# Matmuls without a reader in TensorE's pauses of a two-layer decoder

### Which function is being tuned?

```python
x = x + rglru_both_ways(layernorm(x), ...)        # gelu, 9 weights of 256x256, two linear scans
x = x + cross_attention(layernorm(x), ctx, ctx)   # 16 heads of 16, per batch 256 queries x 256 keys
x = x + swiglu(layernorm(x))                      # 256 -> 768 -> 256
x = x + state_space(layernorm(x))                 # s = s @ A.T + u @ B per token
x = x + masked_cross_attention(layernorm(x), ctx) # 16 heads, key mask
x = x + quantised_ffn(layernorm(x))               # 256 -> 1024 -> 256

# quantised_ffn: each of its two linears quantises its input to int8 by the
# 99.5% quantile of |input| over the whole tensor, and its weights to -1, 0, 1:
amax = max(quantile(abs(x), 0.995), 1e-5); s = 127 / amax
xq = clip(round(x * s), -128, 127) / s
gamma = mean(abs(w)) + 1e-5; wq = clip(round(w / gamma), -1, 1) * gamma
out = xq @ wq.T
```

### Which lines change?

Two helpers issue matmuls into PSUM banks whose values nobody reads: `keep_warm(k, bank)`, k times 128 columns of bfloat16 ones against ones, and `keep_busy(k, bank)`, k times 512 columns of the bfloat16 weights of the last sublayer. They are put into TensorE's stream before waits: 70 and 20 ahead of the first normalisation's transposes, 4 in each P1 job of batch 0, 8, 16 and 10 in the OT, XT and PJ jobs that close an attention, 8 before the last transposes, and 3 to 12 at each wait of both searches and of the rounding after them. Nothing is removed, and no other engine's stream changes.

```diff
--- before.py
+++ after.py
@@ -1202,6 +1202,20 @@
                                                 start=(k == 0), stop=(k == nk - 1))
                 last.then_inc(done, 1)
 
+            def keep_busy(k, bank=0):
+
+                for _ in range(k):
+                    nc.tensor.matmul(ps[:, bank, :], ones_b[:, :], w1b[:, 0:512], start=True, stop=True)
+
+            def keep_warm(k, bank):
+
+                for _ in range(k):
+                    nc.tensor.matmul(ps[:, bank, 0:P], ones_b[:, :], ones_b[:, :], start=True, stop=True)
+
+            pe.wait_ge(consts_set, 4)
+            keep_warm(70, 7)
+            pe.wait_ge(ln_aggr, 1)
+            keep_warm(20, 7)
             pe.wait_ge(ident_loaded, 16)
             for kind, g in LN0_ORDER:
                 if kind == "T":
@@ -1257,6 +1271,7 @@
 
                     pe.wait_ge(s[job[0] + "_done"], ORDER[job][2] + 1)
 
+                closing = False
                 for job in jobs:
                     _, bank, _, before, ring = ORDER[job]
                     kind, b, h = job
@@ -1269,7 +1284,15 @@
                     if kind in ("P1", "P2"):
                         rows_ = slice(HP * (h % 4), HP * (h % 4) + HP)
                         q, k = A["q"][rows_, h // 4, b * S:(b + 1) * S], A["k"][h // 4][rows_, b * S:(b + 1) * S]
+                    if (b, h) == (NB - 1, HG - 1) and kind == "O":
+                        closing = True
+                    elif kind == "O":
+                        closing = False
+                    elif closing and kind in ("OT", "XT", "PJ"):
+                        keep_warm({"OT": 8 * (h == 0), "XT": 16, "PJ": 10}[kind], 3)
                     if kind == "P1":
+                        if n == 0 and b == 0:
+                            keep_warm(4, 3)
                         for qt in range(2):
                             last = nc.tensor.matmul(ps[:, bank, qt * S:(qt + 1) * S], q[:, qt * P:(qt + 1) * P], k, start=True, stop=True)
                     elif kind == "P2":
@@ -1459,6 +1482,9 @@
 
             for g in range(NG):
                 pe.wait_ge(resid[4], NB)
+                if g == NG - 1:
+                    pe.wait_ge(wtern_step, 6)
+                    keep_busy(8, 7)
                 pe.wait_ge(h5_step, 2 * (g + 1))
                 transposes(5, g, h5)
             pe.wait_ge(h5_done, NG)
@@ -1477,19 +1503,26 @@
                     last.then_inc(s["counted"], 1)
 
                 q = s
+                if n:
+                    keep_busy(6)
                 pe.wait_ge(q["parts"], 1)
                 nc.tensor.matmul(ps[:, 4, 0:1], ones_f[:, :], part[:, 0:1], start=True, stop=True).then_inc(q["summed"], 1)
                 for rnd in range(n + 1):
+                    keep_busy(10 if n else 7)
                     pe.wait_ge(q["parts"], rnd + 2)
                     pe.wait_ge(q["act_parts"], 2 * rnd + 2)
                     nc.tensor.matmul(ps[:, 4, 0:NTHR], ones_f[:, :], part[:, 0:NTHR], start=True, stop=True).then_inc(q["summed"], 1)
                 if n == 0:
+                    keep_busy(7)
                     pe.wait_ge(q["parts"], 3)
                     nc.tensor.matmul(ps[:, 5, :], ones_b[:, :], fine_hits, start=True, stop=True).then_inc(q["summed"], 1)
+                    keep_busy(6)
                     pe.wait_ge(q["parts"], 4)
                     nc.tensor.matmul(ps[:, 6, :], ones_f[:, :], spread_top, start=True, stop=True).then_inc(q["summed"], 1)
                 pe.wait_ge(q["parts"], 4 if n else 5)
                 nc.tensor.matmul(ps[:, 7, 0:1], ones_f[:, :], k_all if n else part[:, 0:1], start=True, stop=True).then_inc(q["summed"], 1)
+                if n == 0:
+                    keep_busy(3)
                 pe.wait_ge(q["flag_set"], 1)
                 overflow = pe.value_load(flag[0:1, 0:1], min_val=0, max_val=P)
                 with pe.If(overflow != 0):
@@ -1498,9 +1531,15 @@
                     pe.wait_ge(s["parts"], 5 if n else 6)
                     nc.tensor.matmul(ps[:, 6, 0:P], ones_f[:, :], slots(5)[:, 0:P], start=True, stop=True).then_inc(s["counted"], 1)
 
+            pe.wait_ge(wtern_step, 6)
+            keep_busy(6)
+            pe.wait_ge(h5_top, 2 * NG - 2)
+            keep_busy(4)
             pe.wait_ge(h5_top, 2 * NG)
             count(0, KD * TOK)
-            pe.wait_ge(wtern_step, 6)
+            keep_busy(6)
+            pe.wait_ge(QT[0]["scale_step"], 2)
+            keep_busy(12)
             pe.wait_ge(QT[0]["quant_step"], 1 + KD)
             for n in range(NT):
                 m, g = n // NG, n % NG
@@ -1522,6 +1561,9 @@
             pe.wait_ge(f1_gelu, NT)
             pe.wait_ge(tm_top, NT)
             count(1, 8 * TOK)
+            keep_busy(6)
+            pe.wait_ge(QT[1]["scale_step"], 2)
+            keep_busy(8)
 
             for k in range(8):
                 pe.wait_ge(QT[1]["quant_step"], 1 + k + 1)
```

### What did one profiled run look like?

The page is one execution under the profiler, slowest core; times in us unless marked ns, Lnnn a source line. Parts: engine busy times, 40 slices in busy tenths (PEclk is TensorE's granted clock), DMA queues, the critical chain, the costliest instruction groups (busy, mean ns, idle before and its releaser), DMA issues.

```text
span 931.2 us, 13221 instructions
## 1 busy us (share of the span) xinstructions
PE 836.1 (90%) x5426; PEld 528.8 (57%) x5429; DVE 479.3 (51%) x1031; ACT 371.4 (40%) x603; POOL 146.9 (16%) x155
## 2 busy tenths in 40 slices
PE   5999998999999789999679999999999999972936
PEld 3444357766666564447554767785466666651415
DVE  5032978677777311221221413256267777656775
ACT  3445833265665431110014211212246565643653
POOL 4930012131000100000014010032013214130000
PEclk9999989699999999999899999999999999986977
DMA  9000451000000100000013000000000000000002
GB/s 322 14 0 1 152 200 56 23 2 2 2 1 1 57 35 1 0 1 0 1 55 105 0 1 1 1 7 0 1 13 2 1 2 2 1 1 1 1 1 91
DMA packets 15901, 26.94 MB, mean 29 GB/s; under 512 B 1120, under 2 KB 12000, under 8 KB 15072
## 3 DMA queue, kind: packets, MB, share of 16 engines
q1 hardware_dynamic: 15328, 25.94, 7.9%
q0 software_dynamic: 512, 0.13, 0.1%
HBM read 23.88 MB, written 2.10 MB: 28 GB/s over the span
## 4 chain that ended last, share of the span: by engine, by line
PE 81%; DVE 11%; ACT 3%; issue 2%; POOL 1%; DMA 0%; DVEq 0%; SPq 0%; another core or an unknown queue 0%; ACTq 0%; POOLq 0%
PE ps L1279 12%; PE ps L1191 11%; PE ps L1345 9%; PE ps L1290 6%; PE ps L1386 6%; PE ps L1201 6%; PE ps L1274 6%; PE ps L1368 5%; PE ps L1306 3%; PE ps L1184 2%; PE ps L1284 2%; PE ps L1234 2%; DVE stats L651 2%; PE ps L1529 2%; PE ps L1511 2%
## 5 line engine op out<-in xcount | busy, mean ns | idle before, releaser
L765 DVE TENSOR_REDUCE arena<-ps 128x2 f32<-128x512 f32 x256 | 165.2, 686 | 89.0 <-PE ps L1274 88.6
L533 ACT ACTIVATE xn<-ps 128x512 f32<-128x512 f32 x256 | 138.6, 597 | 113.2 <-PE ps L1279 113.2
L1274 PE MATMUL ps<-arena 32*128 32x256 f32 x896 | 149.3, 415 | 1.6 <-DVE arena L765 1.5
L1279 PE MATMUL ps<-arena 32*128 32x256 f32 x896 | 129.9, 406 | 0.0
L1191 PE MATMUL ps<-arena,wA 128*128 128x512 f32 x256 | 113.9, 605 | 1.4 <-ACT arena L508 1.4
L1274 PEld LDWEIGHTS ps<-arena 32*128 32x128 f32 x896 | 99.2, 192 | 12.5 <-DVE arena L765 7.0
L1279 PEld LDWEIGHTS ps<-arena 32*128 32x128 f32 x896 | 86.1, 188 | 30.7 <-ACT xn L533 20.5
L1191 PEld LDWEIGHTS ps<-arena,wA 128*128 128x128 f32 x256 | 49.7, 196 | 62.4 <-issue 60.7
L1345 PE MATMUL ps<-arena,wB 128*128 128x512 f32 x192 | 82.6, 592 | 0.0
L1290 PE MATMUL ps<-xn,arena 128*32 128x256 f32 x1024 | 69.1, 388 | 1.8 <-ACT arena L542 1.8
L384 POOL TENSOR_SCALAR rstd<-mv 128x4 f32<-128x4 f32 x24 | 6.4, 265 | 391.4 <-DVE mv L655 391.4
(11 more groups left out here) (230 smaller groups left out, 1211.4 us busy)
## 6 DMA issues: line engine op xcount, KB each, us to landing
arena<-in_ctx_k SPq DMA_DIRECT2D x2, 2048.0 KB, 7.5
arena<-in_ctx_v SPq DMA_DIRECT2D x2, 2048.0 KB, 12.6
x<-in_x SPq DMA_DIRECT2D x4, 512.0 KB, 6.0
wA<-in_w_rglru SPq DMA_DIRECT2D x1, 2048.0 KB, 12.1
arena<-in_ctx_T SPq DMA_DIRECT2D x1, 2048.0 KB, 7.5
xn<-in_w SPq DMA_DIRECT2D x2, 1024.0 KB, 6.9
out_x<-x SPq DMA_DIRECT2D x4, 512.0 KB, 3.5
wB<-in_w_gate_up SPq DMA_DIRECT2D x1, 1536.0 KB, 11.3
```

The source lines that it names most:

```text
L533: nc.scalar.activation(probs[:, u % 2, :, h % 4, :], ps[:, bank, :].rearrange("p (k q) -> p k q", k=2), ACT.Exp, scale=DH ** -0.5 if n els ...
L765: nc.vector.tensor_reduce(A["m"][:, h // 8, :, h // 4 % 2, HP * (h % 4) + R_MAX], ps[:, bank, :].rearrange("p (q k) -> p q k", q=2), AX.X, ...
L1274: last = nc.tensor.matmul(ps[:, bank, qt * S:(qt + 1) * S], q[:, qt * P:(qt + 1) * P], k, start=True, stop=True)
L1279: last = nc.tensor.matmul(ps[:, bank, kt * S:(kt + 1) * S], k[:, kt * P:(kt + 1) * P], q, start=True, stop=True)
```

### What were the times without the change?

| | before |
|---|---|
| TensorE matmul busy | 836.1 us, 90% of the span |
| VectorE, ScalarE, GpSimd busy | 479.3, 371.4, 146.9 us |
| chain that ended last, by engine | PE 81%, DVE 11%, ACT 3% |
| granted TensorE clock, 175 to 186 us | 0.72 |
| granted clock from 827 to 838, 838 to 850, 850 to 862 us | 0.69, 0.72, 0.50 |
| granted clock from 885 to 897, 897 to 908 us | 0.90, 0.50 |
| pauses of TensorE in the first search | 2.08, 3.05, 5.56 us |
| pause before the first linear's first matmul | 6.51 us |
| pauses of TensorE in the second search | 2.03, 4.15, 4.11 us |
| pause before the second linear's first matmul | 5.18 us |
| closing of the second attention: pauses before OT, XT, PJ | 0.60, 1.09, 0.78 us |
| its projection's 8 instructions, against those of the batch before | 2.93 us, 1.99 us |
| four matmuls of the first quantised linear, steady spacing | 0.86 us |

### Did it help?

Slower: a run takes 2.1% more time than it did.

The kernel with the change takes 949.86 us, the median of four runs (947.47 to 950.46), beside 929.85 us of the kernel before (928.48 to 930.9), now the median of four too. The ratio is 1.0211, with a 95% interval of 1.0186 to 1.0236: slower by about 20 us.

What follows compares the result with a forecast made beforehand. TensorE was taken to bound most stages, alternating with VectorE where the change acts. Full-clock gains by stage summed to 13 us, of which three quarters, 10 us, were taken: 921 us, 915 to 927.5 in 8 of 10 cases.

Steps and rivals of the forecast that it cites:

- the lead: Start of the first attention: half clock lost some 8 us of TensorE time; at VectorE's 0.65 us a bank, perhaps 5 gainable.
- The condition: Lead of the first attention: fillers must fit there beside the scores for the perhaps 5 us to be had.
- The way to the other side: Fillers don't hold the clock and overrun waits: 0.4 us per 16 lead jobs, 2 to 3 at others; 943 us; slower 0.04.
- The first features: Start: eight feature matmul instructions took 4.70 us against 3.5 at full clock; with the transposes ahead, about 2 us gain.
- The projection that closes the second attention: Closing of the second attention: 2.93 against 1.99 us at full clock, 0.9 us gain.
- The first linear's first four groups: First quantised linear: four groups took 5.57 us instead of 4 x 0.86 at full clock, 2.1 us gain.
- The second linear: Second quantised linear: 128 matmuls took 16.49 us, 13.4 at full clock, but the rounding feeds them; 2.3 us gain.
- The first search: First search: two float32 matmuls on its path run at half clock; full clock gains about 1 us.
- the 8 us that the forecast had outside the lead: Terms outside the lead: start 2 us, second attention's closing 0.9, first search 1, first linear 2.1, second linear 2.3.

### Why was the prediction wrong?

The forecast was 921 us, 915 to 927.5; the kernel took 949.86 us, 2.1% more than before instead of 1% less.

**The main cause** is the four fillers in each of the sixteen P1 jobs that lead the first attention. A P1 job uses 32 of the array's 128 rows, and before the change the scores of three heads ran side by side: 12 instructions in 1.15 us. A filler on all 128 rows between them lets only one head run at a time: its four instructions alone took 1.13 us, 2.07 at half clock. The lead, from its first scores to the first P2, took 36.2 instead of 13.0 us, and the whole first attention 187.0 instead of 163.1. With these fillers alone added to the kernel before it took 953.03 us; with them alone taken out of the change, 926.95 us; with as many on the 32 rows of the job's own head, 919.06 us; with the 64 in one block before the first job, 929.5 us; with one in each job instead of four, 942.53 us.

**What the clock added.** From 157 to 190 us the granted clock was 0.51, and jobs started 2.54 us apart instead of 1.38. At 1.38 us the lead would have taken some 21 us, an estimate from fifteen jobs, so about 8 of the 23 us are the lost overlap by itself and the rest is that the single heads also ran at half clock. Half clock without the wide fillers cost little: with the lead fillers taken out the clock was 0.51 and 0.50 in the lead too, and it took 168.05 - 154.10 = 14.0 us.

**The step that failed** was the lead. The forecast took it for a place with room: VectorE needs 0.65 us a bank, the scores were thought to leave space for fillers beside them, and the clock held by them was to give some 5 us. The condition, that the fillers fit beside the scores, was named and not examined, and the sum has no term for what a filler does to them. In fact a filler on all 128 rows put an end to the sharing: a single head's scores take 1.13 us, and 0.65 us a bank was reached only with three heads at once. These fillers didn't hold the clock either. The matmul's shape in the rows, `32*128` against the filler's `128*128`, was the warning. With fillers on the neighbour's rows the one trace there is has the forecast's gain: the clock at 1.00 through the lead and 157.5 us for the first attention, 5.6 less than before. Six of ten runs took 919 us, the other four 928 to 931, so that the cause of this gain is open.

**The way to the other side missed the same step.** It put 0.4 us on each lead job for overrun and ended at 943 us; the job lost 2.54 - 0.95 = 1.6 us, half clock against half clock. That it came near the measured time is luck: it also wanted overruns of 2 to 3 us each at half clock before the last transposes and before both linears. The last transposes and the first linear still waited for VectorE after their fillers (0.81 and 0.20 us). The way from the second search's first sum to the second linear took only 0.3 us more.

**What was right.** Where fillers stand in true pauses, full clock was worth about what the slow rows promised. The first features were done 21.34 - 19.14 = 2.2 us earlier, forecast 2; 0.3 of that was there before the first transposes. The projection that closes the second attention took 1.99 instead of 2.93 us, forecast 0.9. The first linear's first four groups took 3.47 instead of 5.57 us, forecast 2.1. The second linear took 14.16 instead of 16.49 us, forecast 2.3. The first search was forecast to gain 1 us and gained nothing in all: 0.9 after its first sum, which the fillers ahead of it had delayed by 1.1. At the second search's first sum 0.9 us of the first linear's gain was lost in the same way.

**The two parts beside each other.** Without the lead fillers the change gained 4.3 us in its medians (931.26 to 926.95), about half of the 8 us that the forecast had outside the lead. The overruns account for some 2 of that, yet taking out the fillers ahead of both searches' first sums gained nothing (926.77 us): the sums came earlier, the clock fell behind them, and later fillers overran. What makes up the rest isn't shown.

### What carries over to other kernels?

Before a filler is put beside real matmuls, compare the rows of the array that both use: here one matmul of 128 columns on all 128 rows was enough to end the side-by-side run of matmuls on 32, and the price was that of the work that no longer overlapped. Look for several `32*128` instructions that take together as long as one, and put fillers on the same rows as the neighbour, or in a stretch where TensorE truly waits. A filler between the last data and the sum that a chain waits for is on the path, even where the pause ahead of it looked free: ten of them delayed the first search's sum by 1.1 us.

### What did the runs show of the hardware that was not expected?

A busy TensorE isn't always a fast one. With the change TensorE was recorded busy without a gap for 33 us of the lead, wide fillers among its matmuls, and the granted clock was 0.51, that is 1.2 GHz nearly throughout. In the 4 us ahead of that it was recorded busy without a gap too, and the clock was 1.00. The windows of the kernel after:

```profile
153.00:157.00 4.00, 4.00 (x30) 2.84 (x28) 1.00 (x2) 3.65 (x4) 0.00 (x0) 1.00 0.48 121
157.00:190.00 33.00, 33.00 (x107) 19.78 (x108) 9.48 (x15) 0.25 (x1) 0.00 (x0) 0.51 0.10 34
```

In the lead these were single heads on 32 rows. With fillers on the 32 rows of each job's own head, and several heads at once, the clock stayed at 1.00 through the same stage in the one trace that there is.

The same fillers don't always bring the same clock. Of six traces with the 90 fillers at the start, four have the first eight feature instructions in 3.60 us. With the 64 lead fillers in a block they took 4.45 us, and with neither the lead fillers nor those ahead of the searches' first sums 4.25, though TensorE's stream was the same up to there.

And a pause of 2.99 us in the scans, beside which the change puts nothing, was followed by 16.91 us for 32 matmul instructions before the change and by 14.46 after it. That makes the trace with the change some 2 us shorter, a gain that the forecast didn't have. It goes with the change: with the lead fillers alone the 32 instructions took 16.98 us, and of the six traces with the fillers at the start five have 14.46 and one 15.70. Why isn't shown. The timeline before, then after:

```profile
117.20 16.91 PE L1234 MATMUL ps<-arena,wA 128*128 128x512 f32 x32 [2.99 <-DVE arena L717]
```

```profile
114.99 14.46 PE L1248 MATMUL ps<-arena,wA 128*128 128x512 f32 x32 [2.99 <-DVE arena L717]
```
